# Rotary attention: the late probabilities turned by VectorE in blocks and moved through DRAM, the values product three steps behind the scores

## The chip, the cores and the metric

One Trainium2 chip, one core of it. The metric is the device time of one execution in microseconds (us). The program is one launch that computes a two-layer tower; the change touches one stage of it, the rotary attention of the first layer, which takes some 400 of the 1823 us.

Names: PE is TensorE (matmuls and transposes; PEld are its weight loads), DVE is VectorE, ACT is ScalarE, POOL is GpSimd, SP is SyncE, which here only issues DMAs.

## The reference, cut to what matters

```python
def _L0_attn_ref(x, wq_w, wq_b, wk_w, wk_b, wv_w, wv_b, wo_w, wo_b):
    q = (x @ wq_w + wq_b).reshape(b, l, NH, HD)
    ...
    q = apply_rope(q, pos, ROPE_BASE)
    k = apply_rope(k, pos, ROPE_BASE)
    ...
    scores = jnp.einsum('bnqh,bnkh->bnqk', q, k) / scale
    causal = jnp.tril(jnp.ones((l, l), bool))
    scores = jnp.where(causal, scores, jnp.finfo(scores.dtype).min)
    attn = jax.nn.softmax(scores, axis=-1)
    ctx = jnp.einsum('bnqk,bnkh->bnqh', attn, v)
    ctx = ctx.transpose(0, 2, 1, 3).reshape(b, l, D)
    return ctx @ wo_w + wo_b
...
h = h + _L0_attn_ref(_layernorm(h, axis=-1), ...)
```

Here there are 16 sequences (called batches) of 256 tokens, D is 256, and 16 heads have 16 numbers each. All of it is in float32.

## The kernel before, in words

The stage is `rotary_attention`. Each engine runs a program of its own, written out by hand in the order in which it shall run; semaphores (`need`) hold it where it needs another engine's work. Batches 0, 1 and the last are written out, those between run in a loop on each engine. A batch has four steps (`AS` = 4); a step does four heads (`AG` = 4) for 256 queries. Keys after the query are masked, so of the 2 x 2 squares of 128 x 128 probabilities of a head three are needed: two whose keys are the first 128 tokens (early keys) and one whose keys and queries are the last 128 (late keys).

What one step `g` of batch `b` goes through (step number `s` = 4b + g):

- PE `scores` (L1472, L1476) writes the scores into the PSUM tile `psS`, of which there is only one: the next step's scores wait until DVE has read these.
- DVE `masked` (L1628, L1630) adds the mask, writes `sm` and finds the row maxima. One call does two heads; two calls make a step.
- ACT `exps` (L1756, L1758) writes the probabilities `pr` (two buffers, by step parity).
- PE `p_transposes` turns them, since the values product needs keys on the partitions: X and Y (L1485, L1486) hold the early-key squares of two heads each, Z (L1490) the late-key squares of four heads.
- ACT `p_evac` copies X, Y (L1766, to `pT0`) and Z (L1769, to `pT1`) from PSUM to SBUF.
- PE `pv` (L1504, L1508) multiplies with the values `vpad` into `psA`. Before the change this comes one step behind the scores: during step `g`, after `p_transposes` of step `g`-1.

In each batch there is, beside the four steps: for the next batch DVE `stats` and `normalise` (with POOL's `inverse_deviation` between), PE `x_transposes`, PE `qk_proj` in two halves (L1441), DVE `rotate` in two halves (L1609, L1610), POOL `rope` in two halves (L1380, L1382, L1385), which adds the rotated parts and writes `qpad`, PE `slots` (L1461, units KQ0 to KQ3), which turns `qpad` into the layout of the scores, and DVE's copies of them to `qkT` (L1614); PE `v_proj` and DVE `values`; and for the batch before ACT `context`, POOL `expand`, PE `spread`, DVE `weigh`, PE `out_proj` (L1528, unit O), DVE `residual` (L1647) and, one batch later, `survey` and `survey_end` (statistics for the next stage). PE does both halves of `slots` KQ0 and KQ1 for the next batch in step 3, and they need both halves of `rope`.

All PE results but `psS` and `psA` go through a ring of three PSUM banks. The table `SEATING` gives each unit its bank, in PE's order; a unit can be written when the unit ahead of it in that bank has been read (`claim` waits for `free`).

## Time and profile before

| what | value |
|---|---|
| median of 3 runs (lowest, highest) | 1822.65 us (1822.48, 1822.66) |
| the profiled execution: its time, its span | 1825.04 us, 1823.3 us |
| PE busy in the span | 1675.9 us (92%) |
| DVE, ACT, POOL busy in the span | 1368.6 (75%), 1145.5 (63%), 568.4 us (31%) |
| rotary stage | about 1000 to 1404 us of the span |
| one batch in the loop | 23.53 us |
| granted PE clock, mean of the span | 0.973 of full speed |

A share of the span is an average over six stages with different limits, so that the stage is read by itself: windows, waits and the timeline of single batches. A busy PE is not PE at its peak, since the ends of its matmuls are modelled; how far its starts lie apart says more.

### The profile page before, as it was taken

To read this page: it belongs to the slowest core of one execution; us is meant where nothing else is said; L and a number is where in the kernel's file an instruction comes from. 1 tells how busy PE (TensorE), PEld (TensorE's weight loads), DVE (VectorE), ACT (ScalarE), POOL (GpSimd) and SP (SyncE) were. 2 spreads that over 40 slices of the span, in tenths; PEclk is the share of its full clock that TensorE was granted. 3 is DMA by queue.
4 is the path that set the end of the run, shared out by engine and by line. 5 is a ranking of instruction groups with operands and counts; after the bars stand their busy time and mean duration, and the time that the engine had idled before them with its cause. 6 is when DMAs were issued, how large, how long until landed. Compare 5 with 4: busy or idle time off the path is not lost. (4 is left out here: it accounts for less than half of the span.)

```text
span 1823.3 us, 35565 instructions
## 1 busy us (share of the span) xinstructions
PE 1675.9 (92%) x10639; PEld 1222.0 (67%) x10658; DVE 1368.6 (75%) x4454; ACT 1145.5 (63%) x3232; POOL 568.4 (31%) x866
## 2 busy tenths in 40 slices
PE   5799999999999999999998899999996767999787
PEld 4577777777777777666665576677764336887444
DVE  4578888888888888444142688888885988998786
ACT  2455555555555555422222688988996877885996
POOL 4622333222333221210000333333440503443454
PEclk9899999999999999999999899999998988999999
DMA  5976666666666666240000000000000000000011
GB/s 152 216 222 200 196 196 195 196 188 194 196 197 197 192 195 185 83 159 1 0 1 1 1 2 0 0 0 0 0 0 1 1 1 1 1 1 1 18 36 41
DMA packets 108513, 158.04 MB, mean 87 GB/s; under 512 B 13168, under 2 KB 89456, under 8 KB 108144
## 3 DMA queue, kind: packets, MB, share of 16 engines
q1 hardware_dynamic: 106864, 152.59, 27.9%
q0 software_dynamic: 1536, 4.20, 1.5%
q8 instruction: 40, 0.66, 0.1%
q14 instruction: 73, 0.60, 0.1%
HBM read 87.53 MB, written 69.21 MB: 86 GB/s over the span
## 5 line engine op out<-in xcount | busy, mean ns | idle before, releaser
L573 ACT ACTIVATE t_pr<-t_sm,t_nmx 128x256 f32<-128x256 f32 x512 | 253.3, 496 | 84.2 <-DVE t_nmx L418 84.2
L418 DVE CUSTOM_DVE_ANT_0 t_sm<-t_ring,t_mask 128x256 f32<-128x256 f32 x512 | 181.6, 421 | 118.4 <-PE t_ring L318 94.4
L296 PE MATMUL t_ring<-t_xT,t_wqk 128*128 128x256 f32 x1024 | 233.4, 381 | 0.8 <-ACT t_xT L590 0.8
L296 PEld LDWEIGHTS t_ring<-t_xT,t_wqk 128*128 128x128 f32 x1024 | 195.8, 191 | 27.7 <-ACT t_xT L590 1.1
L436 DVE TENSOR_SCALAR t_pr<-t_pr,t_rsu 128x256 f32<-128x256 f32 x512 | 159.6, 384 | 0.0
L582 ACT ACTIVATE t_at<-t_ring,t_bv 128x256 f32<-128x256 f32 x128 | 53.7, 471 | 166.3 <-PE t_ring L351 166.3
L1008 ACT ACTIVATE m_hid<-m_psH,m_bias 128x512 f32<-128x512 f32 x64 | 44.0, 687 | 175.5 <-PE m_psH L929 175.5
L448 DVE STREAM_TRANSPOSE t_st<-t_pr 128x1024 f32<-128x1024 f32 x124 | 146.5, 1218 | 0.0
L1756 ACT ACTIVATE r_pr<-r_sm,r_nmx 128x256 f32<-128x256 f32 x256 | 130.3, 509 | 14.6 <-DVE r_nmx L1630 14.6
L351 PE MATMUL t_ring<-t_pT,t_vs 128*64 128x256 f32 x1024 | 128.6, 393 | 11.6 <-DMA t_pT<-t_blocks 8.4
L318 PE MATMUL t_ring<-t_qk 64*128 64x256 f32 x1024 | 130.1, 394 | 4.4 <-DVE t_qk L426 2.3
L306 PE MATMUL t_ring<-t_wv,t_xT 128*128 128x256 f32 x512 | 126.6, 390 | 0.0
L1628 DVE CUSTOM_DVE_ANT_0 r_sm<-r_psS,kr_mask 128x256 f32<-128x256 f32 x256 | 106.7, 417 | 24.1 <-PE r_psS L1476 20.9
L929 PE MATMUL m_psH<-m_xT,m_w 128*128 128x512 f32 x256 | 121.2, 596 | 3.4 <-ACT m_xT L1000 3.4
L362 PE MATMUL t_psO<-t_wo,t_at 128*128 128x256 f32 x512 | 122.2, 382 | 0.9 <-ACT t_at L582 0.9
L939 PEld LDWEIGHTS m_psO<-m_w,m_hid 128*128 128x128 f32 x512 | 96.2, 190 | 37.8 <-issue 23.4
L318 PEld LDWEIGHTS t_ring<-t_qk 64*128 64x128 f32 x1024 | 95.5, 190 | 38.6 <-issue 27.0
L939 PE MATMUL m_psO<-m_w,m_hid 128*128 128x256 f32 x512 | 121.2, 380 | 0.0
L646 POOL TENSOR_SCALAR t_rs<-t_mv 128x2 f32<-128x2 f32 x32 | 8.9, 278 | 332.3 <-DVE t_mv L489 232.1
L306 PEld LDWEIGHTS t_ring<-t_wv,t_xT 128*128 128x128 f32 x512 | 95.3, 196 | 23.9 <-issue 16.2
L351 PEld LDWEIGHTS t_ring<-t_pT,t_vs 128*64 128x64 f32 x1024 | 68.6, 138 | 63.1 <-issue 28.8
L362 PEld LDWEIGHTS t_psO<-t_wo,t_at 128*128 128x128 f32 x512 | 97.8, 192 | 14.8 <-ACT t_at L582 1.6
(315 smaller groups left out, 3932.5 us busy)
## 6 DMA issues: line engine op xcount, KB each, us to landing
t_blocks<-t_st SPq DMA_DIRECT2D x496, 128.0 KB, 2.3
t_pT<-t_blocks SPq DMA_DIRECT2D x124, 512.0 KB, 4.2
out_dram<-b_res SPq DMA_DIRECT2D x16, 256.0 KB, 2.1
t_tokb<-in_tok_x_dram SPq DMA_DIRECT2D x16, 128.0 KB, 4.7
m_w<-in_mlp_W_dram SPq DMA_DIRECT2D x2, 1024.0 KB, 8.0
m_braw<-in_ter_w_dram SPq DMA_DIRECT2D x2, 1024.0 KB, 12.2
t_wqk<-in_tok_Wq_dram SPq DMA_DIRECT2D x4, 256.0 KB, 4.2
t_wqk<-in_tok_Wk_dram SPq DMA_DIRECT2D x4, 256.0 KB, 4.9
```

The costliest lines, as they stand in the source:

```text
L296: m = pe.matmul(out[:, i * T:(i + 1) * T], wqk[:, u, j, k, i * P:(i + 1) * P], xT[:, k, :], start=(k == 0), stop=(k == KB - 1))
L306: m = pe.matmul(out[:, t * 2 * P:(t + 1) * 2 * P], xT[:, k, :].rearrange("p (m t) -> p t m", t=NT)[:, t], wv[:, u, k, :], start=(k == 0), ...
L318: m = pe.matmul(outs[h][0][:, t * T:(t + 1) * T], qk[h * DH:(h + 1) * DH, i, 0, t * P:(t + 1) * P], qk[h * DH:(h + 1) * DH, i, 1, :], star ...
L351: m = pe.matmul(out[h * DH:(h + 1) * DH, i * T:(i + 1) * T], vs[:, u, k, c:c + DH], pT[:, u % 2, i, :, k, h * DH:(h + 1) * DH].rearrange(" ...
L362: m = pe.matmul(psO[:, t * D:(t + 1) * D], at[:, i, t * P:(t + 1) * P], wo[:, 2 * u + i, :], start=(u == 0 and i == 0 and t == 0), stop=(u ...
L418: m = dve.tensor_tensor_reduce(sm[:, i, j, :], ps_in[:, t * T:(t + 1) * T], mask[:, par, t, :], -1.0, UNSET, ALU.add, ALU.min, nmx[:, i, j ...
L436: m = dve.tensor_scalar(pr[:, par, i, j, :], pr[:, par, i, j, :], rsu[:, i, j:j + 1], None, ALU.mult)
L448: dve.transpose(st[:, par, i, :, :, :].rearrange("p j k (h a) -> p h j k a", a=32), pr[:, par, i, :, :].rearrange("p h (j b k) -> p (h j) ...
L573: m = nc.scalar.activation(pr[:, par, i, j, :], sm[:, i, j, :], ACT.Exp, bias=nmx[:, i, j:j + 1], scale=-1.0, accum_out=su[:, par, i, j:j ...
L929: m = pe.matmul(psH[:, j % 2, :], w1[:, kb, j * P:(j + 1) * P], xT[:, kb, :], start=(kb == 0), stop=(kb == KB - 1))
L939: m = pe.matmul(psO[:, t, :], hid[:, j % 2, t * P:(t + 1) * P], w2[:, j, :], start=(j == 0 and t % 2 == 0), stop=(j == FB - 1), skip_group ...
L1756: nc.scalar.activation(pr[:, par, h, 0:T], sm[:, par, h, 0:T], ACT.Exp, bias=nmx[:, par, h, 1:2], scale=-1.0, accum_out=su[:, 1, blk, h, f ...
```

## The change

The late-key squares (Z) of all steps but the last two leave PE and ACT. DVE turns them in one instruction per step as 32 x 32 blocks (`late_blocks`, into the new tile `zst`), and SP moves the blocks to where a whole transposition would have put them: four stores to a DRAM tensor `r_late` and one load from it to `pT1`. `z_turned`, `z_parted` and `z_moved` are the semaphores of these three. `late_blocks` of a step stands in DVE's program behind `masked` of the next step.

`pv` comes three steps behind the scores: `pT0` and `pT1` get four buffers, `vpad` two. `context` and `weigh` come later by that, `out_proj` of batch b-2 stands in step 0 of batch b instead of in step 3 of batch b-1, and `residual` with it. The ring is seated anew: Y3 now stands behind QK1 in bank 1. The loop does two batches in each turn.

```diff
-SEATING = (("X0", 0), ("Y0", 1), ("Z0", 2), ("KQ2", 0), ("V", 1),
-           ("X1", 2), ("Y1", 0), ("Z1", 1), ("XT", 2), ("KQ3", 0), ("QK0", 1),
-           ("X2", 2), ("Y2", 0), ("Z2", 1), ("REC", 2), ("QK1", 0),
-           ("X3", 1), ("Y3", 2), ("Z3", 0), ("O", 1), ("KQ0", 2), ("KQ1", 0))
-AHEAD_UNITS = ("XT", "QK0", "QK1", "KQ0", "KQ1")
-BEHIND_UNITS = ("X0", "Y0", "Z0", "REC", "O")
+STEPS = B * AS
+PE_TURNED = STEPS - 2
+SEATING = (("X0", 0), ("Y0", 1), ("Z0", 0), ("KQ2", 2), ("O", 0), ("V", 1),
+           ("X1", 2), ("Y1", 0), ("XT", 1), ("KQ3", 2), ("QK0", 0),
+           ("X2", 1), ("Y2", 2), ("REC", 0), ("QK1", 1),
+           ("X3", 2), ("Y3", 1), ("Z3", 2), ("KQ0", 2), ("KQ1", 1))
...
-        vpad = sb("vpad", [P, 2 * NT, 272], F32)
+        vpad = sb("vpad", [P, 2, 2 * NT, 272], F32)
...
-        pT0 = sb("pT0", [P, AG, T], F32)
-        pT1 = sb("pT1", [P, AG, P], F32)
+        pT0 = sb("pT0", [P, AS, AG, T], F32)
+        pT1 = sb("pT1", [P, AS, QB, AG, 32], F32)
+        zst = sb("zst", [P, 2, QB, AG * 32], F32)
+        late = nc.dram_tensor("r_late", (2, QB, 32, QB, AG * 32), F32, kind="Internal").ap()
...
+            @block.sync
+            def _(sp):
+                for s in range(PE_TURNED):
+                    par, g = s % 2, s % AS
+                    sp.wait_ge(z_turned, s + 1)
+                    need(sp, z_moved, 16 * (s - 1))
+                    for q in range(QB):
+                        sp.dma_start(late[par, :, :, q, :].rearrange("j b c -> b j c"),
+                                     zst[q * 32:(q + 1) * 32, par, :, :]).then_inc(z_parted, 16)
+                    sp.wait_ge(z_parted, 16 * QB * (s + 1))
+                    need(sp, pv_done, s - 3)
+                    sp.dma_start(pT1[:, g, :, :, :].rearrange("p q h a -> p (q h a)"),
+                                 late[par].rearrange("j b q c -> (j b) (q c)")).then_inc(z_moved, 16)
...
-                    out, done = claim("Z%d" % at_step, turn)
-                    for h in range(AG):
-                        m = pe.transpose(out[:, h * P:(h + 1) * P], pr[:, par, h, P:T], ident[:, :])
-                    m.then_inc(done, 1)
...
+                    else:
+                        need(pe, z_moved, 16 * (b * AS + g + 1))
...
-                def batch(b, first, final):
-                    s = b * AS
+                def batch(b, odd, first, final):
+                    s, second = b * AS, isinstance(b, int) and b == 1
                     scores(b, 0)
                     if not first:
                         p_transposes(s - 1, 1, b, 0)
                     slots(b, 2, b)
+                    if not (first or second):
+                        out_proj(b - 2, b)
+                    v_proj(b)
                     if not first:
-                        pv(b - 1, 3, b, 0)
-                    v_proj(b)
+                        pv(b - 1, 1, 1 - odd)
 
                     scores(b, 1)
                     p_transposes(s, 0, b, 1)
...
                     slots(b, 3, b)
                     if not final:
                         qk_proj(b + 1, 0)
-                    pv(b, 0, b, 1)
+                    if not first:
+                        pv(b - 1, 2, 1 - odd)
 
                     scores(b, 2)
                     p_transposes(s + 1, 1, b, 2)
...
                         spread(b - 1, b)
                     if not final:
                         qk_proj(b + 1, 1)
-                    pv(b, 1, b, 2)
+                    if not first:
+                        pv(b - 1, 3, 1 - odd)
 
                     scores(b, 3)
-                    p_transposes(s + 2, 0, b, 3)
-                    if not first:
-                        out_proj(b - 1, b)
+                    p_transposes(s + 2, 0, b, 3, final)
                     if not final:
                         slots(b + 1, 0, b)
                         slots(b + 1, 1, b)
-                    pv(b, 2, b, 3)
+                    pv(b, 0, odd)
...
-                pv(B - 1, 3, B, 0)
+                p_transposes(STEPS - 1, 1, B, 0, True)
+                out_proj(B - 2, B)
+                pv(B - 1, 1, 1)
+                pv(B - 1, 2, 1, True)
+                pv(B - 1, 3, 1, True)
                 spread(B - 1, B)
-                out_proj(B - 1, B)
+                out_proj(B - 1, B + 1)
...
+                def late_blocks(s, par):
+
+                    need(dve, exp_done, 2 * (s + 1))
+                    carried(dve, d_passed)
+                    need(dve, z_parted, 16 * QB * (s - 1))
+                    dve.transpose(zst[:, par, :, :].rearrange("p j (h a) -> p h j a", a=32),
+                                  pr[:, par, :, P:T].rearrange("p h (j b) -> p h j b", b=32)).then_inc(z_turned, 1)
...
+                def batch(b, odd, first, final):
+                    s, late_start = b * AS, isinstance(b, int) and b < 2
                     masked(s, 0, 0)
                     if not first:
                         inverse_sums(b - 1)
                     masked(s, 0, 1)
+                    if not first:
+                        late_blocks(s - 1, 1)
                     if not final:
                         stats(b + 1)
                     slots(b, 2, b)
                     if not final:
                         normalise(b + 1)
-                    values(b)
+                    if not late_start:
+                        residual(b - 2, b)
+                    values(b, odd)
 
                     masked(s + 1, 1, 0)
                     masked(s + 1, 1, 1)
+                    late_blocks(s, 0)
                     slots(b, 3, b)
-                    if not late:
-                        survey(b - 2, b - 1)
+                    if not late_start:
+                        survey(b - 2, b)
                     if not final:
                         rotate(b + 1, 0)
 
                     masked(s + 2, 0, 0)
                     masked(s + 2, 0, 1)
-                    if not first:
-                        weigh(b - 1, b)
-                    if not late:
+                    late_blocks(s + 1, 1)
+                    if not late_start:
                         survey_end(b - 2)
                     if not final:
                         rotate(b + 1, 1)
...
 
                     masked(s + 3, 1, 0)
                     masked(s + 3, 1, 1)
+                    if not final:
+                        late_blocks(s + 2, 0)
                     if not first:
-                        residual(b - 1, b)
+                        weigh(b - 1, b)
                     if not final:
...
-                def p_evac(turn, at_step):
+                def p_evac(b, g, whole=False):
+
+                    turn, at_step = (b, g + 1) if g < AS - 1 else (b + 1, 0)
+                    need(act, pv_done, b * AS + g - 3)
                     for pair, name in ((0, "X%d"), (1, "Y%d")):
...
-                    ps_in, done = emptied("Z%d" % at_step, turn)
-                    nc.scalar.activation(pT1[:, :, :].rearrange("p h t -> p (h t)"), ps_in[:, :], ACT.Copy).then_inc(done, 1)
```

What moves, by the order of the instructions. First PE's rows in the loop at the end of a batch: the last of `p_transposes` of step 3, then what follows up to `pv`. Before:

```order
L1486 MATMUL r_ring<-k_ident,r_pr 128x128
L32 REGISTER_ALU
L1490 MATMUL r_ring<-k_ident,r_pr 128x128 x4
L1528 MATMUL r_ring<-kr_wo,r_at 128x256 x4
L32 ISA
L32 REGISTER_ALU
L1461 MATMUL r_ring<-k_ident,r_qpad 128x128 x4
L32 REGISTER_ALU
L1461 MATMUL r_ring<-k_ident,r_qpad 128x128 x4
L1504 MATMUL r_psA<-r_pT,r_vpad 32x256 x4
L1508 MATMUL r_psA<-r_pT,r_vpad 32x128 x4
```

The same place in the changed kernel (L1503 is Y3, L1478 `slots`, L1528 and L1532 `pv`):

```order
L1502 MATMUL r_ring<-k_ident,r_pr 128x128
L1503 MATMUL r_ring<-k_ident,r_pr 128x128
L32 ISA
L32 REGISTER_ALU
L1478 MATMUL r_ring<-k_ident,r_qpad 128x128 x4
L32 REGISTER_ALU
L1478 MATMUL r_ring<-k_ident,r_qpad 128x128 x4
L32 REGISTER_ALU
L1528 MATMUL r_psA<-r_pT,r_vpad 32x256 x4
L1532 MATMUL r_psA<-r_pT,r_vpad 32x128 x4
```

Z3 (L1490) and `out_proj` (L1528 of the kernel before) no longer stand between Y3 and `slots`.

Second DVE's rows in step 0 of the loop, from `stats` (BN_STATS) to `values` (r_vpad). Before:

```order
L1590 BN_STATS r_st<-H 128x6
L1595 BN_AGGR r_mv<-r_st 128x2 x2
L32 REGISTER_ALU
L1614 COPY r_qkT<-r_ring 128x512
L1601 TENSOR_SCALAR kr_xn<-H,r_mv,r_rs 128x256 x2
L32 ISA
L1619 COPY r_vpad<-r_ring 128x4x8x16
```

In the changed kernel, from `late_blocks` on:

```order
L1668 STREAM_TRANSPOSE r_zst<-r_pr 128x4x4x32
L1619 ISA
L1619 BN_STATS r_st<-H 128x6
L1619 ISA
L1619 BN_STATS r_st<-H 128x6
L1624 BN_AGGR r_mv<-r_st 128x2 x2
L32 ISA
L1643 COPY r_qkT<-r_ring 128x512
L1630 TENSOR_SCALAR kr_xn<-H,r_mv,r_rs 128x256 x2
L1684 ISA
L1684 TENSOR_TENSOR H<-H,r_ring 128x512
L1648 COPY r_vpad<-r_ring 128x4x8x16
```

The transposition stands ahead of `stats`, `residual` (L1684) ahead of `values`.

Third DVE's rows in step 2 of the loop, from the last of `masked` to the second `rotate`. Before:

```order
L1630 ISA r_nmx 128x1
L32 REGISTER_ALU
L1642 TENSOR_TENSOR r_at<-r_cx,r_ring 128x512
L1666 BN_AGGR r_smv<-r_st 128x2 x2
L1670 REGISTER_ALU
L1670 COPY k_mean<-r_smv 128x2
L32 REGISTER_ALU x2
L1609 TENSOR_TENSOR r_t<-r_ring,kr_cosT 128x512
L1610 TENSOR_TENSOR r_t<-r_ring,kr_sinT 128x512
```

In the changed kernel:

```order
L1659 ISA r_nmx 128x1
L32 REGISTER_ALU
L1668 STREAM_TRANSPOSE r_zst<-r_pr 128x4x4x32
L1703 BN_AGGR r_smv<-r_st 128x2 x2
L1707 REGISTER_ALU
L1707 COPY k_mean<-r_smv 128x2
L32 REGISTER_ALU x2
L1638 TENSOR_TENSOR r_t<-r_ring,kr_cosT 128x512
L1639 TENSOR_TENSOR r_t<-r_ring,kr_sinT 128x512
```

A transposition has taken the place of `weigh` (L1642) ahead of `rotate`; `weigh` stands in step 3 now, behind another transposition.

## Rows read from the trace of the kernel before

**Rows 1.** Six batches: length, busy PE, PEld, DVE, ACT, POOL (instructions), clock, DMA share, GB/s.

```profile
1086.24:1227.44 141.20, 137.38 (x1347) 99.32 (x1346) 119.51 (x534) 127.18 (x468) 55.72 (x78) 1.00 0.00 0
```

**Rows 2.** Waits in the same six batches: us in total, times, longest.

```profile
ACT r_pT L1766 <- PE r_ring L1486: 14.0, 24, 0.8
DVE r_sm L1628 <- PE r_psS L1476: 8.4, 18, 0.7
DVE H L1647 <- PE r_ring L1528: 5.8, 6, 1.0
```

**Rows 3.** PE's timeline in one batch: start, us, instruction, idle before it.

```profile
1204.56 0.60 PE L1490 MATMUL r_ring<-k_ident,r_pr 128*128 128x128 f32 x4
1204.99 0.64 PE L1461 MATMUL r_ring<-k_ident,r_qpad 128*128 128x128 f32 x4
1205.94 0.64 PE L1504 MATMUL r_psA<-r_pT,r_vpad 128*32 128x256 f32 x8 [0.32 <-ACT r_pT L1769]
...
1222.73 1.97 PE L1528 MATMUL r_ring<-kr_wo,r_at 128*128 128x256 f32 x8
1224.54 1.04 PE L1461 MATMUL r_ring<-k_ident,r_qpad 128*128 128x128 f32 x8
1225.50 0.64 PE L1504 MATMUL r_psA<-r_pT,r_vpad 128*32 128x256 f32 x8
...
1226.29 0.71 PE L1472 MATMUL r_psS<-r_qkT 32*128 32x256 f32 x8
```

**Rows 4.** DVE's timeline in the same batch.

```profile
1203.91 0.42 DVE L1628 CUSTOM_DVE_ANT_0 r_sm<-r_psS,kr_mask 128x256 f32<-128x256 f32 x1 [0.69 <-PE r_psS L1476]
...
1216.19 0.42 DVE L1628 CUSTOM_DVE_ANT_0 r_sm<-r_psS,kr_mask 128x256 f32<-128x256 f32 x1 [0.25 <-PE r_psS L1476]
...
1219.84 0.69 DVE L1609 TENSOR_TENSOR r_t<-r_ring,kr_cosT 128x512 f32<-128x512 f32 x1 [0.19 <-PE r_ring L1441]
1220.45 0.68 DVE L1610 TENSOR_TENSOR r_t<-r_ring,kr_sinT 128x512 f32<-128x512 f32 x1
...
1227.44 0.43 DVE L1628 CUSTOM_DVE_ANT_0 r_sm<-r_psS,kr_mask 128x256 f32<-128x256 f32 x1 [0.69 <-PE r_psS L1476]
```

**Rows 5.** POOL's timeline in the same batch: first and last instruction of the second rope.

```profile
1221.21 0.73 POOL L1380 TENSOR_TENSOR r_turned<-r_t,kr_rb 128x256 f32<-128x256 f32 x1 [2.41 <-DVE r_t L1610]
...
1222.71 1.27 POOL L1385 TENSOR_TENSOR r_qpad<-r_t,r_turned 128x512 f32<-128x512 f32 x1
```

**Rows 6.** DVE's timeline in the first stage: two block transpositions and what follows.

```profile
408.32 2.36 DVE L448 STREAM_TRANSPOSE t_st<-t_pr 128x1024 f32<-128x1024 f32 x2
410.61 0.82 DVE L426 TENSOR_SCALAR t_qk<-t_ring,t_bq 128x256 f32<-128x256 f32 x2
```

**Rows 7.** DMA issues of the first stage: times, KB each, median us to landing.

```profile
t_blocks<-t_st SPq DMA_DIRECT2D x496, 128.0 KB, 2.3
t_pT<-t_blocks SPq DMA_DIRECT2D x124, 512.0 KB, 4.2
```

**Rows 8.** Timeline of a later stage: PE behind two idle times.

```profile
1732.80 1.59 PE L2542 MATMUL j_T<-k_identb,b_hi 128*128 128x128 bf16 x16 [2.19 <-DVE b_hi L2649]
...
1805.18 1.07 PE L2542 MATMUL j_T<-k_identb,b_hi 128*128 128x128 bf16 x16 [1.90 <-DVE b_hi L2649]
```

**Rows 9.** Windows behind those idle times, and at the rotary stage's start (columns as Rows 1).

```profile
1733.00:1734.00 1.00, 1.00 (x15) 1.00 (x13) 1.00 (x1) 0.00 (x0) 1.00 (x1) 0.58 0.02 8
1805.00:1806.00 1.00, 0.82 (x15) 0.82 (x16) 1.00 (x2) 0.54 (x2) 0.73 (x1) 1.00 0.00 0
1012.00:1014.00 2.00, 1.84 (x8) 1.57 (x8) 0.69 (x1) 0.00 (x0) 0.06 (x1) 0.50 0.00 0
```

**Rows 10.** Timeline of PE and DVE at the rotary stage's start.

```profile
1012.16 1.94 PE L1461 MATMUL r_ring<-k_ident,r_qpad 128*128 128x128 f32 x8 [4.71 <-issue]
...
1014.03 1.24 PE L1472 MATMUL r_psS<-r_qkT 32*128 32x256 f32 x8
...
1015.91 0.42 DVE L1628 CUSTOM_DVE_ANT_0 r_sm<-r_psS,kr_mask 128x256 f32<-128x256 f32 x1 [1.09 <-PE r_psS L1476]
```

More of the change, by code:

```diff
@@ L1257 @@
 RING = 3
-SEATING = (("X0", 0), ("Y0", 1), ("Z0", 2), ("KQ2", 0), ("V", 1),
[3 rows of a table removed]
-AHEAD_UNITS = ("XT", "QK0", "QK1", "KQ0", "KQ1")
-BEHIND_UNITS = ("X0", "Y0", "Z0", "REC", "O")
+STEPS = B * AS
+PE_TURNED = STEPS - 2
+SEATING = (("X0", 0), ("Y0", 1), ("Z0", 0), ("KQ2", 2), ("O", 0), ("V", 1),
[3 rows of a table added]
+TURNS = {"XT": (-1, B - 2), "QK0": (-1, B - 2), "QK1": (-1, B - 2), "KQ0": (-1, B - 2), "KQ1": (-1, B - 2),
+         "X0": (1, B), "Y0": (1, B), "REC": (1, B), "O": (2, B + 1), "Z0": (B, B), "Z3": (B - 1, B - 1)}
 def seats():
     taken, places = [0] * RING, {}
-    for turn in range(-1, B + 1):
+    for turn in range(-1, B + 2):
         for name, bank in SEATING:
-            ahead, behind = name in AHEAD_UNITS, name in BEHIND_UNITS
-            if turn == -1 and not ahead or turn == B and not behind:
-                continue
-            if turn == 0 and behind or turn == B - 1 and ahead:
-                continue
-            taken[bank] += 1
-            places[name, turn] = bank, taken[bank]
-    per = [sum(1 for _, bank in SEATING if bank == i) for i in range(RING)]
-    return places, per
+            low, high = TURNS.get(name, (0, B - 1))
+            if low <= turn <= high:
+                taken[bank] += 1
+                places[name, turn] = bank, taken[bank]
+    return places, [sum(1 for name, bank in SEATING if bank == i and name not in ("Z0", "Z3")) for i in range(RING)]
 SEATS, PER_TURN = seats()
@@ L1487, in p_transposes, with pv @@
                         m.then_inc(done, 1)
-                    out, done = claim("Z%d" % at_step, turn)
-                    for h in range(AG):
-                        m = pe.transpose(out[:, h * P:(h + 1) * P], pr[:, par, h, P:T], ident[:, :])
-                    m.then_inc(done, 1)
-                def pv(b, g, turn, at_step):
+                    if whole:
+                        out, done = claim("Z%d" % at_step, turn)
+                        for h in range(AG):
+                            m = pe.transpose(out[:, h * P:(h + 1) * P], pr[:, par, h, P:T], ident[:, :])
+                        m.then_inc(done, 1)
+                def pv(b, g, odd, whole=None):
                     blk, par = g // 2, g % 2
-                    for name in ("X%d", "Y%d", "Z%d"):
+                    turn, at_step = (b, g + 1) if g < AS - 1 else (b + 1, 0)
+                    for name in ("X%d", "Y%d"):
                         bank, n = seat(name % at_step, turn)
                         need(pe, free[bank], n)
+                    if whole:
+                        bank, n = seat("Z%d" % at_step, turn)
+                        need(pe, free[bank], n)
+                    else:
+                        need(pe, z_moved, 16 * (b * AS + g + 1))
                     if g == 0:
@@ L1522, in out_proj @@
                 def out_proj(b, turn):
-                    bank, n = seat("REC", turn)
+                    bank, n = seat("REC", turn - 1)
                     need(pe, free[bank], n)
@@ L1681, in gates_and_decays, with batch @@
                     dve.reciprocal(k["sig"][:, :], k["isig"][:, :]).then_inc(e_chain, 1)
-                def batch(b, first, final):
-                    s, late = b * AS, isinstance(b, int) and b < 2
+                def batch(b, odd, first, final):
+                    s, late_start = b * AS, isinstance(b, int) and b < 2
                     masked(s, 0, 0)
@@ L1785, in batch @@
                     exps(b, 1)
-                    p_evac(b, 2)
+                    p_evac(b, 1)
                     exps(b, 2)
-                    p_evac(b, 3)
+                    p_evac(b, 2, final)
+                    if not first:
+                        context(b - 1)
                     exps(b, 3)
```

62 lines of the change are left out of this document (34 added, 28 removed).

## The prediction

> **What bounds the kernel now.** I read the busy times of the stage first, then who waits for whom in it, then one batch engine by engine. In six batches of the loop, 141.20 us, so 23.53 a batch, PE is busy 22.90 us a batch (97%), ACT 21.20, DVE 19.92 and POOL 9.29, with PE's clock granted in full [rows 1]. The waits agree: ACT's longest is for PE's transposes (14.0 us in 24 waits), DVE's are for PE's scores (8.4 us, 1.40 a batch) and for `out_proj` (5.8 us, 0.97 a batch) [rows 2]. PE itself waits little; the clearest place is `pv`, which stands behind ACT's copy of Z by 0.32 us [rows 3]. So PE sets the pace, ACT has 2.3 us to spare and DVE 3.61.
>
> One more thing is to be seen at the end of a batch, since it has no wait yet. DVE ends the second `rotate` at 1221.13 (1220.45 and 0.68) [rows 4], POOL's rope runs from there to 1223.98, 2.85 us [rows 5], and only then may PE's `slots` KQ0 begin. It began at 1224.54, and found everything ready: from 1222.73 on PE had `out_proj` to do, 1.81 us [rows 3]. That `out_proj` is what hides the rope.
>
> **The change part by part.** *Off PE and ACT.* Four transposes of Z start 0.43 us before what follows them (1204.56 to 1204.99); four steps make 1.72 us a batch, and the 0.32 of the `pv` behind ACT's copy goes too, as `pv` now uses copies that are three steps old: 2.04 [rows 3]. PE by itself would then need 21.49. ACT loses its copies of Z; it was not the bound and gets further from it.
>
> *Onto DVE.* A block transposition of 128x512 is not in the trace. Two of 128x1024 took 2.29 us up to the next start (408.32 to 410.61), 1.145 each [rows 6]. Half of that is 0.57, the lower end, with no fixed part; the whole duration of a 128x512 instruction is 0.69, the upper end; such instructions start 0.61 apart (1219.84 to 1220.45) [rows 4]. I take 0.60, nearest to the like-sized neighbours. Four a batch are 2.40, so DVE works 22.32 a batch. Of its 3.61 idle, 1.40 is the wait for scores, 0.97 that for `out_proj` and 0.19 one of `rotate` [rows 2, 4]; 1.05 is left, which are waits in DVE's own chain (POOL's powers between `stats` and `normalise`, above all) and stays. The 0.69 ahead of a batch's first `masked` stays too, as these scores need DVE's copy of KQ0 [rows 4]. That makes 22.32 + 1.05 + 0.69 = 24.06: DVE alone, with PE never late, already needs 0.53 more than a batch takes now.
>
> *The order.* `out_proj` leaves step 3 for step 0, where `residual` follows it; `weigh` goes from step 2 to step 3. PE then has nothing between Y3 and `slots`, and the rope is bare. The loop that closes a batch, from scores to the next batch's scores:
>
> - scores to the first `masked`: 1.15 (1226.29 [rows 3] to 1227.44 [rows 4]).
> - first `masked` to the end of the second `rotate`: 17.22 now (1203.91 to 1221.13), less the waits for PE of 0.25 and 0.19 [rows 4], which go with PE's slack; three blocks come in, 1.80; `residual` comes in and `weigh` goes out, two instructions of the size of `rotate`'s, 0.61 each, which cancel: 18.58.
> - the rope: 2.85 [rows 5].
> - KQ0 and KQ1, 0.96, and `pv`, 0.79, which stand ahead of the scores on PE (1224.54, 1225.50, 1226.29) [rows 3].
>
> The sum is 24.33, 0.80 more than 23.53. The DVE sum of 24.06 lies below it, so this loop is the bound, not DVE's queue. It begins with 1.15, where the fourth block, `weigh` and the copies of KQ0 and KQ1 lie beside the rope and cost nothing; were the rope quicker, they would be the 24.06.
>
> *What PE does meanwhile.* Y3 takes the bank that QK1 held, so it starts when `rotate` ends; four transposes last 0.60 as Z's do [rows 3]; then PE stands until the rope is done: 2.85 less 0.60, 2.25 us of idle in each batch. Elsewhere in this trace such idle time has a price. After 2.19 us of it [rows 8] the granted clock was 0.58 in the stretch from 1733, a mean of its two levels, 2.4 and 1.2 GHz; after 1.90 us it was still 1.00 [rows 8, 9]. PE was busy before each, as it will be here. 2.25 lies beyond the one that cost. At half clock, as at the stage's start [rows 9], the eight transposes of KQ0 and KQ1 last 1.94 [rows 10] against 1.04 [rows 3], 0.90 more; scores to `masked` take 1.88 (1014.03 to 1015.91) [rows 10] against 1.15, 0.73 more; `pv` has no such row, and I put 0.6 on its 0.79 by the ratio of these two. All three are on the loop: 2.2 if the fall comes before PE resumes, 0.73 if it comes just ahead of the scores. I take the middle, 1.45, in two batches of three, since 2.25 is only a little past the bracket of 1.90 and 2.19: 0.97 a batch.
>
> The Trainium skill (TensorE: Matmul & The Clock Gate, section on HAM oscillation) also warns of loops in which the array waits in every turn, but takes only longer waits than 2.25 us for harmful. By it the clock would stay, and the time be that of the first rival below. The 2.19 us of this trace speaks against that limit, and I follow the trace.
>
> *The DMAs.* SP issues five a step in a stage where it had none. A store of 128 KB landed in 2.3 us and a load of 512 KB in 4.2, in a stage with busy queues [rows 7]; these are half as large. With the four stores in flight together the way takes 6.5 us, one after another 13.4. The turned block is ready one and a half to two steps behind its scores and needed at the end of the third step, so at 24.33 / 4 = 6.1 a step there are some ten to twelve us. I take the 6.5: hidden. At 13.4 PE would wait about 1.2 to 3 us a batch.
>
> *The ends.* In batches 0 and 1 DVE has no `residual`, `survey` or `survey_end`, so that they get shorter; the stage's end gets an `out_proj` (1.81) and two `pv` (0.79 each) more in a row, 3.4 [rows 3]. I set these against each other as +1.5, give or take 3. The larger memset of `vpad` lies on POOL before PE needs it.
>
> **The sum.** (0.80 + 0.97) x 13 batches (2 to 14) + 1.5 = 24.5. The profiled execution took 1825.04 us for a span of 1823.3; it becomes 1849.5. The runs shown have a median of 1822.65, 2.4 lower, so 1847.
>
> **The rivals.**
>
> 1. *The clock holds.* Same loop without falls: 0.80 x 13 + 1.5 = 11.9, so 1834.5. For it: 2.25 is close to the bracket, and PE is busy on both sides. Against: the 2.19.
> 2. *The rope stays hidden* and DVE's queue is the bound, 24.06: 0.53 x 13 + 1.5 = 8.4, so 1831. It needs a rope of 0.27 us less, or Y3 and KQ0 later than I think for another reason. With blocks of 0.57 it is 0.12 a batch less, with 0.69 rival 1 is 0.27 more.
> 3. *Faster: the blocks fill DVE's idle time* (3.61 is more than 2.40) and PE sets the pace at 21.49: -2.04 x 13 + 1.5 = -25, so 1798. This decides if DVE no longer waits for scores at all and the rope is ready when PE comes. Against it: the waits that would have to vanish are not PE's doing; a batch's first scores need DVE's own copies.
> 4. *No change*: DVE's sum is too high by half a us a batch, and the loop closes at about 23.5: 1823 to 1826.
> 5. *The way through DRAM is late* by 1.2 us or more in each batch, on top of my sum: 1863 or more. The slack of about two steps speaks against.
>
> **How the numbers follow.** Forecast 0.43, rival 1 0.20, rival 2 0.13, rival 3 0.10, rival 4 0.07, rival 5 0.07. The forecast is that of the likeliest, 1847, whose own range is 1840 to 1854 (falls in a third of the batches to nearly all). 1824 to 1858 takes in the forecast with falls in every batch, rivals 1 and 2 and about half of 4, and leaves out rivals 3 and 5. A measurement of this kernel can tell about 0.2%, 3.6 us: slower than that 0.83, faster 0.10, within 0.07.
>
> **What would show it.** A batch of 24.3 us or more between first `masked` starts. PE idle of about 2.2 us ahead of the KQ0 transposes, released by POOL's last rope instruction. DVE busy about 22.3 a batch, its blocks 0.60 apart from what follows. Granted clock below 1.00 in windows of the loop, with KQ0, `pv` or the scores stretched. No wait of `pv` for a DMA. Wrong I would be if PE shows no idle time ahead of KQ0, if the blocks take much less than 0.57, or if `masked` is found waiting for scores in the middle of a batch.

## The result, and the profile after

The changed kernel takes 1851.49 us (median of 4 runs, 1849.71 to 1852.34); the kernel before, beside it, 1822.66 us (4 runs). The ratio is 1.0152, 95% interval 1.0134 to 1.0170: slower by 29 us. The profiled execution took 1851.22 us for a span of 1849.3; by the traces the span grew by 26.1.

A batch is measured from one `inverse_sums` on DVE (the reciprocal of `r_su`) to the next. Batches 2 to 14 took 23.53 us each before; they now take 24.41 in five cases and 25.3 to 25.95, 25.67 in the mean, in eight. The mean is 25.19. Windows of the changed kernel answer to [rows 1]: first the thirteen batches together, then two long ones and a short one (columns: length, busy PE, PEld, DVE, ACT, POOL, granted clock, DMA share, GB/s).

```profile
1062.70:1390.12 327.42, 289.27 (x2704) 199.97 (x2703) 287.76 (x1210) 254.65 (x962) 120.27 (x169) 0.96 0.30 85
1062.70:1088.43 25.73, 22.73 (x212) 15.76 (x210) 22.22 (x96) 19.71 (x75) 9.24 (x13) 0.93 0.31 84
1088.43:1114.23 25.80, 22.79 (x210) 15.55 (x208) 22.12 (x96) 19.53 (x75) 9.24 (x13) 0.93 0.32 92
1114.23:1138.64 24.41, 21.40 (x212) 14.92 (x210) 22.11 (x94) 19.73 (x76) 9.25 (x13) 1.00 0.29 76
```

The long batches are those whose clock is below 1.00. In a short one PE is busy 21.4 us of 24.4, where it was 22.9 of 23.5; DVE is busy 22.1, where it was 19.9. DVE has the higher share now.

PE's timeline at the end of a short batch answers to [rows 3] (start, us, instruction, idle before it):

```profile
1333.96 0.27 PE L1503 MATMUL r_ring<-k_ident,r_pr 128*128 128x128 f32 x1
1336.34 1.09 PE L1478 MATMUL r_ring<-k_ident,r_qpad 128*128 128x128 f32 x8 [2.10 <-POOL r_qpad L1402]
1337.36 0.64 PE L1528 MATMUL r_psA<-r_pT,r_vpad 128*32 128x256 f32 x8
...
1338.15 0.71 PE L1489 MATMUL r_psS<-r_qkT 32*128 32x256 f32 x8
```

and at the end of a long one, with the clock around it:

```profile
1083.02 1.97 PE L1478 MATMUL r_ring<-k_ident,r_qpad 128*128 128x128 f32 x8 [2.10 <-POOL r_qpad L1402]
1084.91 1.08 PE L1528 MATMUL r_psA<-r_pT,r_vpad 128*32 128x256 f32 x8
...
1086.15 0.71 PE L1489 MATMUL r_psS<-r_qkT 32*128 32x256 f32 x8
```

```profile
1080.00:1082.00 2.00, 0.71 (x5) 0.42 (x4) 2.00 (x16) 1.73 (x6) 1.78 (x3) 1.00 0.24 66
1082.00:1084.00 2.00, 0.98 (x5) 0.99 (x6) 1.48 (x6) 2.00 (x10) 1.71 (x3) 0.62 0.58 159
1084.00:1086.00 2.00, 2.00 (x21) 1.17 (x19) 1.38 (x2) 1.53 (x8) 0.08 (x1) 0.53 0.32 80
```

PE has nothing to do for 2.10 us ahead of `slots` KQ0 in both. In this long batch the clock is near half when PE resumes, so that the eight transposes take 1.97 in place of 1.09 us and `pv`'s first half 1.08 in place of 0.64; the scores are at full speed again. Three of the eight long batches are of this kind, 25.84 us in the mean. In the other five (25.56) the clock falls only one us or more after PE resumes, as behind the `slots` that began at 1108.76, and `pv` and the scores are slow instead:

```profile
1108.80:1109.80 1.00, 1.00 (x12) 0.83 (x12) 0.76 (x2) 1.00 (x5) 0.72 (x2) 0.99 0.46 147
1109.80:1111.80 2.00, 2.00 (x21) 1.09 (x24) 0.94 (x2) 1.48 (x8) 0.02 (x1) 0.50 0.38 102
```

The last of the eight, batch 14, fell behind a shorter idle time, 1.88 us.

DVE's timeline in the short batch that ends at 1339.31 answers to [rows 4]:

```profile
1314.89 0.42 DVE L1657 CUSTOM_DVE_ANT_0 r_sm<-r_psS,kr_mask 128x256 f32<-128x256 f32 x1 [0.99 <-PE r_psS L1493]
...
1317.32 0.71 DVE L1668 STREAM_TRANSPOSE r_zst<-r_pr 128x512 f32<-128x512 f32 x1
1317.95 0.71 DVE L1619 BATCH_NORM_STATS2 r_st<-H 128x6 f32 x2
...
1320.32 0.73 DVE L1630 TENSOR_SCALAR kr_xn<-H,r_mv,r_rs 128x256 f32 x2 [0.67 <-POOL r_rs L1375]
...
1331.89 0.17 DVE L1707 COPY k_mean<-r_smv 128x2 f32 x1 [0.22 <-DVE r_smv L1703]
...
1332.70 0.68 DVE L1639 TENSOR_TENSOR r_t<-r_ring,kr_sinT 128x512 f32<-128x512 f32 x1
1333.29 0.41 DVE L1657 CUSTOM_DVE_ANT_0 r_sm<-r_psS,kr_mask 128x256 f32<-128x256 f32 x1
...
1337.03 1.29 DVE L1643 COPY r_qkT<-r_ring 128x512 f32<-128x512 f32 x2 [0.24 <-PE r_ring L1478]
1339.31 0.42 DVE L1657 CUSTOM_DVE_ANT_0 r_sm<-r_psS,kr_mask 128x256 f32<-128x256 f32 x1 [0.99 <-PE r_psS L1493]
```

From the first row to the last is one batch. The four waits behind the first row are all that the profile lists of DVE's idle time in it: 0.67, 0.22, 0.24 and 0.99, 2.12 us. The other 22.30 of 24.42 are its own work, with some 0.2 us of shorter gaps. Between the first `masked` and the second `rotate` it does not wait for PE: 0.67 is for POOL's powers and 0.22 for its own `survey_end`. From the end of `rotate` (1333.38) DVE works without a pause until 0.24 us before the copy of KQ0, in the time of POOL's rope, which PE spends idle.

The DMAs of the change, by the page (times, KB, median us to landing), answer to [rows 7]:

```profile
r_late<-r_zst SPq DMA_DIRECT2D x248, 64.0 KB, 1.8
r_pT<-r_late SPq DMA_DIRECT2D x62, 256.0 KB, 2.6
```

**Where the 26.1 us went.** Batches 2 to 14: 13 x 1.65 = 21.5, of which 13 x 0.88 is the longer batch at full clock and 8 x 1.26 the fallen clock. The rest is 4.6: the stage's first `inverse_sums` 0.6 later, the first batch 1.7 shorter, the drain 6.7 longer and the stages behind it 1.0 shorter. The drain is counted from the end of batch 14 to the next stage's first matmul on PE (`j_P`), 1369.75 to 1404.99 before. After, it is 1390.12 to the row of `j_P` below. First the last `out_proj` before, then three rows after, then PE's clock in twelve us after:

```profile
1395.08 3.65 PE L1528 MATMUL r_ring<-kr_wo,r_at 128*128 128x256 f32 x8 [0.92 <-DVE r_at L1642]
```

```profile
1415.56 3.75 PE L1552 MATMUL r_ring<-kr_wo,r_at 128*128 128x256 f32 x8 [0.78 <-ACT r_pT L1818]
...
1423.55 1.97 PE L1552 MATMUL r_ring<-kr_wo,r_at 128*128 128x256 f32 x8 [1.03 <-DVE r_at L1679]
1432.08 0.37 PE L1950 MATMUL j_P<-k_ident,q_top 128*1 128x128 f32 x1 [6.56 <-DVE q_top L2068]
```

```profile
1408.00:1420.00 12.00, 9.18 (x45) 5.89 (x48) 1.70 (x3) 6.25 (x21) 0.61 (x1) 0.50 0.08 23
```

The added `out_proj`, the first of the two, takes 3.75 us at half clock, where the second takes 1.97 at full. But the last `out_proj` before was slow as well, 3.65, so how much of the 6.7 is due to the clock stays open.

### The profile page after: what moved, and what is told of

Same layout as the page of the kernel before. It is cut to its first block and busy times, and to the rows that moved or that the text cites. A ratio compares the mean times of both kernels' runs of the same rounds, so it can differ in the third digit from the quotient of the medians.

```text
span 1849.3 us, 35537 instructions
## 1 busy us (share of the span) xinstructions
PE 1667.5 (90%) x10410; PEld 1205.1 (65%) x10410; DVE 1402.6 (76%) x4516; ACT 1120.9 (61%) x3170; POOL 568.4 (31%) x866
## 5 line engine op out<-in xcount | busy, mean ns | idle before, releaser
L1814 ACT ACTIVATE r_pT<-r_ring 128x512 f32<-128x512 f32 x128 | 71.7, 595 | 68.5 <-PE r_ring L1503 68.3
```

## The experiments

The theory from the prediction: the loop through DVE's work, POOL's rope, `slots` and the scores, with the rope bare since `out_proj` no longer covers it on PE, sets 24.3 to 24.4 us, and PE's idle time there brings the clock down. Two rivals are to be told from it: DVE's own queue sets the batch and the rope does not count, or the order, and not the blocks, makes it longer. Ratios are to the kernel before, run beside each. In some runs the stage ahead ended several us earlier or later (PE's first `slots` of the rotary stage began between 1011.2 and 1020.8), so the length of a batch tells more than the total.

| run | us, median | ratio, 95% interval | a batch (2 to 14), us | clock there |
|---|---|---|---|---|
| changed kernel | 1851.49 | 1.0152 (1.0134, 1.0170) | 25.19 | 0.96 |
| PE kept busy | 1839.16 | 1.0077 (1.0050, 1.0105) | 24.35 | 1.00 |
| `pv` ahead of `slots` | 1835.39 | 1.0063 (1.0041, 1.0085) | 24.13 | 1.00 |
| before + blocks | 1838.67 | 1.0074 (1.0052, 1.0095) | 24.43 | 1.00 |
| order alone | 1855.18 | 1.0174 (1.0147, 1.0200) | 25.35 | 1.00 |
| no DMAs (part of the work left out) | 1854.48 | 1.0155 (1.0126, 1.0183) | 25.58 | 0.94 |
| no blocks (part of the work left out) | 1818.97 | 0.9962 (0.9951, 0.9972) | 22.94 | 1.00 |
| two blocks, `pv` first | 1846.83 | 1.0124 (1.0107, 1.0141) | 24.85 | 1.00 |
| one block, `pv` first | 1846.96 | 1.0125 (1.0108, 1.0141) | 24.74 | 1.00 |
| order + `v_proj` moved | 1849.37 | 1.0122 (1.0096, 1.0149) | 24.71 | 1.00 |
| two blocks, `v_proj` moved | 1833.01 | 1.0039 (1.0019, 1.0059) | 23.65 | 1.00 |
| one block, `v_proj` moved | 1837.03 | 1.0058 (1.0036, 1.0080) | 24.09 | 1.00 |
| two blocks, refined | 1819.82 | 0.9988 (0.9976, 0.9999) | 23.15 | 1.00 |

**PE kept busy under the rope.**

```diff
+FILL = 17
...
+                    out, done = claim("KQ%d" % g, turn)
+                    if g == 0:
+                        for i in range(FILL):
+                            pe.transpose(out[:, i % 4 * P:(i % 4 + 1) * P], ident[:, :], ident[:, :])
                     need(pe, qk_ready, NT * (b + 1))
-                    out, done = claim("KQ%d" % g, turn)
```

> The changed kernel with one addition: ahead of PE's wait for the next batch's rope, 17 transposes of the identity that nobody reads, into the bank that the next slots overwrite, so that PE is not idle there. Nothing else moves. Theory (the loop through POOL's rope sets 24.4 us per batch, and PE's idle time of 2.1 us costs the rest by bringing the clock to half in 8 of 13 batches): the 2.1 us idle goes, the granted clock stays at 1.00 through the batches, every batch takes 24.42 us as the five undisturbed ones did, about 8 x 1.25 = 10 us less: 1841 us. Rival (the long batches come from something else, such as the moves through DRAM arriving late or VectorE's added work): batches of 25.3 to 25.9 us stay, 1849 to 1853 us. Second rival (the added transposes lie on the path): 1855 us or more.

Every batch from 2 to 13 took 24.35 to 24.38 us. The window of all thirteen (PE's busy time includes the added work):

```profile
1061.79:1378.40 316.61, 302.96 (x2927) 216.26 (x2925) 287.54 (x1210) 255.78 (x963) 120.51 (x169) 1.00 0.31 87
```

The theory's clock part is shown: with PE busy the clock holds, the long batches go and the short ones stay. From 25.19 to 24.35 are 0.84 us a batch, 11 us in all.

**Blocks alone, in the order of before.** `late_blocks` is added to the kernel before at the changed kernel's places, into an unread buffer; PE still turns Z, `out_proj` still stands ahead of `slots`.

```diff
+                    late_blocks(s, 0)
...
+                    need(act, z_turned, s - 1)
```

> The kernel before, with only VectorE's part of the change added: the four block transposes per batch are made at the places of the change, into a buffer that nobody reads, and the exponentials wait for them as in the change. PE still turns the late probabilities itself, and nothing goes through DRAM. Theory (VectorE's four instructions of 0.60 us lie in the loop of a batch, three of them between the slots and the rope): the loop is about as long as in the changed kernel or at least VectorE's sum of 24.06 us, so the batch grows by 0.5 to 0.8 us and the time to 1829 to 1834 us; out_proj still lies under the rope, so the clock stays at 1.00. Rival (the blocks fit into VectorE's idle time, and the loss is due to the new order alone): 1822 to 1824 us. Second rival (PE waits long enough that the clock falls here too): 1840 us or more.

```profile
1065.87:1383.51 317.64, 302.71 (x2914) 214.02 (x2912) 287.57 (x1212) 278.76 (x1015) 120.31 (x169) 1.00 0.00 0
```

A batch takes 24.43 us, the changed kernel's 24.41, though PE does 2 us more and is covered. DVE's rows of one batch, then PE's at its end:

```profile
1211.37 0.42 DVE L1630 CUSTOM_DVE_ANT_0 r_sm<-r_psS,kr_mask 128x256 f32<-128x256 f32 x1 [0.98 <-PE r_psS L1478]
...
1229.19 0.68 DVE L1612 TENSOR_TENSOR r_t<-r_ring,kr_sinT 128x512 f32<-128x512 f32 x1
...
1233.53 1.29 DVE L1616 COPY r_qkT<-r_ring 128x512 f32<-128x512 f32 x2 [0.24 <-PE r_ring L1463]
1235.81 0.42 DVE L1630 CUSTOM_DVE_ANT_0 r_sm<-r_psS,kr_mask 128x256 f32<-128x256 f32 x1 [0.98 <-PE r_psS L1478]
```

```profile
1232.85 1.09 PE L1463 MATMUL r_ring<-k_ident,r_qpad 128*128 128x128 f32 x8 [0.41 <-POOL r_qpad L1387]
...
1234.65 0.71 PE L1474 MATMUL r_psS<-r_qkT 32*128 32x256 f32 x8
```

DVE waits 0.24 and 0.98, as in the changed kernel, and `slots` waits for the rope here too, 0.41 us behind the end of `out_proj`. The batch grew by 0.90, a little more than the theory's 0.5 to 0.8, and the total by more than its 1829 to 1834 us. So the blocks by themselves make the batch as long, and with them in place it does not matter for the length where `out_proj` stands. They do it through the prediction's loop. Its stretches, in us, from the rows shown and the traces of these runs (the last two are told below):

| from, to | forecast | before | changed, short batch | before + blocks | `pv` ahead | no blocks |
|---|---|---|---|---|---|---|
| first `masked`, end of `rotate` | 18.58 | 17.22 | 18.49 | 18.50 | 18.49 | 16.98 |
| end of `rotate`, `slots` KQ0 | 2.85 | 3.41 | 2.96 | 2.98 | 2.98 | 2.97 |
| `slots` KQ0, scores | 1.75 | 1.75 | 1.81 | 1.80 | 1.51 | 1.81 |
| scores, next first `masked` | 1.15 | 1.15 | 1.16 | 1.16 | 1.16 | 1.14 |
| sum | 24.33 | 23.53 | 24.42 | 24.44 | 24.14 | 22.90 |

Before the change `slots` came 0.56 us later than the rope allowed, as PE was behind. With the blocks the loop closes in both orders: `slots` start 0.13 us behind the rope's end, and DVE waits for KQ0.

**`pv` ahead of `slots`.**

```diff
+                    pv(b, 0, odd)
                     if not final:
                         slots(b + 1, 0, b)
                         slots(b + 1, 1, b)
-                    pv(b, 0, odd)
```

> The changed kernel with pv(b, 0) issued ahead of the next batch's two slots in the last step instead of behind them: 0.8 us of work for PE lies under POOL's rope again, as out_proj did before the change. Theory (the loop through the rope sets the batch because the cover was taken away): PE's idle time ahead of the slots falls from 2.1 to about 1.3 us, the clock falls less often or not at all, and the pace comes down towards the sum of VectorE's work, 24.06 us: 13 x (25.19 - 24.1 to 24.4) = 10 to 14 us less, 1837 to 1841 us. Rival (VectorE's queue alone sets the pace at its present 24.4): clock at 1.00, 24.4 us per batch, 1841 us. Second rival (the idle time is given by the rope's own start, so that pv only fills idle time and the loop is as long): 24.4 us per batch or more, 1841 to 1851 us.

```profile
1225.89 1.09 PE L1478 MATMUL r_ring<-k_ident,r_qpad 128*128 128x128 f32 x8
...
1227.40 0.71 PE L1489 MATMUL r_psS<-r_qkT 32*128 32x256 f32 x8 [0.42 <-DVE r_qkT L1643]
```

```profile
1226.58 1.29 DVE L1643 COPY r_qkT<-r_ring 128x512 f32<-128x512 f32 x2 [0.25 <-PE r_ring L1478]
1228.56 0.42 DVE L1657 CUSTOM_DVE_ANT_0 r_sm<-r_psS,kr_mask 128x256 f32<-128x256 f32 x1 [0.69 <-PE r_psS L1493]
```

24.13 us: the wait for the scores is 0.69 where it was 0.99, since `pv` no longer stands between the slots and them, and the clock holds. This is near DVE's sum of the prediction, 24.06, and still 0.60 above the kernel before. But DVE still waits 0.25 for KQ0, whose `slots` start as the rope ends, so it is the loop, 0.30 shorter behind `slots`, and not DVE's queue alone that gives the length.

**No blocks, and no DMAs.** In the first, SP's program and `late_blocks` are taken out of the changed kernel; in the second, SP's program alone. `pT1` holds zeros, so that both leave the late-key part out of the values product.

> The changed kernel with VectorE's four block transposes and the DMAs left out, and PE's work as in the change (the late half of the probabilities is left out of the values product, which reads zeros). Theory (VectorE's 0.60 us per block is in the loop three times, and its sum falls from 24.06 to 21.66 us): the loop is 24.4 - 1.8 = 22.6 us, PE's own work 21.5 us and its idle time ahead of the slots about 1 us, so the clock holds: 22.6 us per batch, 13 x 0.9 = 12 us below the kernel before plus 3 to 5 us at the ends, 1812 to 1816 us. Rival (the new order by itself is slow, as the run with the order alone suggests, where a batch took 25.36 us on 23.5 us of PE's work, 1.8 us of waits on top): 21.5 + 1.8 = 23.3 us per batch, 1823 us. Second rival (PE's idle time ahead of the slots does not depend on VectorE's blocks): 24.4 us, 1838 us or more.

> The changed kernel with its five DMAs per step left out: VectorE still makes all blocks, and nothing waits for a transfer; the values product reads zeros in place of the late half of the probabilities that went through DRAM, so that part of the computation is left out. Theory (the transfers are three steps ahead of their reader and cost nothing; the loop through VectorE and the rope and the fallen clock cost everything): the batches stay at 24.4 us where the clock holds and 25.3 to 25.9 us where it falls, 1846 to 1852 us, as the changed kernel. Rival (the transfers, their share of the DMA engines or the short wait of PE's weight load for them are part of the loss): 24.0 us per batch or less, 1840 us or less.

```profile
1061.83:1360.02 298.19, 272.60 (x2707) 193.22 (x2705) 259.50 (x1160) 252.12 (x963) 120.31 (x169) 1.00 0.00 0
```

```profile
1221.27 0.43 DVE L1644 CUSTOM_DVE_ANT_0 r_sm<-r_psS,kr_mask 128x256 f32<-128x256 f32 x1 [0.99 <-PE r_psS L1480]
...
1237.57 0.68 DVE L1626 TENSOR_TENSOR r_t<-r_ring,kr_sinT 128x512 f32<-128x512 f32 x1
...
1241.22 1.09 PE L1465 MATMUL r_ring<-k_ident,r_qpad 128*128 128x128 f32 x8 [1.66 <-POOL r_qpad L1388]
...
1243.03 0.71 PE L1476 MATMUL r_psS<-r_qkT 32*128 32x256 f32 x8
```

```profile
1085.22:1109.64 24.42, 21.41 (x211) 14.82 (x209) 22.13 (x96) 19.69 (x75) 9.25 (x13) 1.00 0.00 1
1109.64:1134.99 25.35, 22.34 (x205) 15.37 (x204) 22.12 (x94) 19.22 (x74) 9.25 (x13) 0.93 0.00 0
```

Without the blocks (the window and the rows under it) the batch falls to 22.94, 1.47 less than the changed kernel's short ones, between the theory's 22.6 and its rival's 23.3; PE idles 1.66 us ahead of `slots`, and the clock holds. Only the stretch ahead of the rope got shorter, by 1.51: three blocks left it. The fourth left too, from beside the rope, and the stretches there are as long as in the changed kernel. Were DVE's queue the bound, that one would have counted as well. Without the DMAs (the last two windows) a short batch is 24.42 as with them, and the total no smaller. The way through DRAM costs nothing here. That run had two short batches and eleven long ones, which puts its 1854.48 us above the 1846 to 1852 of its theory.

**The order alone.** All Z on PE (`ON_DVE` lists the steps whose Z goes to DVE), no blocks, no DMAs, the ring seated for it:

```diff
+ON_DVE = ()
...
-           ("X3", 2), ("Y3", 1), ("Z3", 2), ("KQ0", 2), ("KQ1", 1))
+           ("X3", 2), ("Y3", 1), ("Z3", 2), ("KQ0", 1), ("KQ1", 2))
...
-                    if whole:
+                    if whole or g not in ON_DVE:
```

> The new order alone: the values product three steps behind the scores, out_proj and residual moved as in the change, two copies of the values, but all late probabilities turned by PE and evacuated by ScalarE as before; VectorE makes no blocks and nothing goes through DRAM. Theory (the loop is lengthened by VectorE's blocks, the order only takes its cover away): without three blocks of 0.60 us the loop is 24.4 - 1.8 = 22.6 us, below PE's own 23.5 us, so the batch stays at 23.5 to 23.7 us and the time at 1823 to 1828 us. Rival (the new order by itself leaves the rope uncovered): PE waits ahead of the slots and the batch takes 24.4 us or more, 1834 us or more.

PE's waits in ten batches (us in total, times, longest):

```profile
PE r_ring L1471 <- POOL r_qpad L1395: 7.3, 10, 0.7
PE r_ring L1495 <- ACT r_pr L1800: 5.1, 9, 0.6
PE r_ring L1451 <- ACT r_xT L1785: 3.4, 10, 0.3
PE r_ring L1501 <- ACT r_pT L1811: 2.5, 10, 0.3
```

The theory missed: 25.35, not 23.5 to 23.7. 1.8 us of waits stand on top of PE's 23.5, 0.73 of them for the rope. The rival's forecast, 24.4 or more, is met: the bare rope costs where PE has all the work, though it is less than half of the waits.

**The order with cover.** `v_proj` and `values` of the next batch go ahead of the next `slots`:

```diff
                     if not final:
+                        v_proj(b + 1)
                         slots(b + 1, 0, b)
```

> The run with the order alone once more (all late probabilities turned by PE, no DRAM), but the values projection of the next batch is made ahead of the next slots in the last step, and evacuated by VectorE there, instead of in the next batch's first step: 1.9 us of PE's work lies under POOL's rope again. Without it a batch took 25.36 us: 23.5 us of PE's work and 1.9 us of waits (0.73 for the rope, 0.57 for the exponentials behind the slots, the rest for evacuations). Theory (the order is slow because the last step has too little work for PE once out_proj is gone): the waits for the rope and for the exponentials go, 23.6 to 24.2 us per batch, 1826 to 1836 us. Rival (the waits belong to the new order as such, or to the banks it uses): 25.0 us or more per batch, 1850 us or more.

24.71, 0.64 less: the waits for the rope and for the exponentials went, and other waits of 0.3 each for evacuations of the banks came. The result lies between the two forecasts. How much of the remaining 1.2 is the new order and how much the bank table, which had to be written anew with it, stays open.

**Part of the steps on VectorE.** In the first two, PE turns two or three of the four steps, `pv` stands ahead of `slots`, and the drain's `out_proj` ahead of the last transposes; in the next two, `v_proj` lies under the rope instead, and the block of the second step, where DVE makes it, stands behind `rotate`.

> A version half way: VectorE makes the blocks of two of the four steps of a batch (the second and third), PE turns the other two; pv(b, 0) goes ahead of the next slots, and in the drain behind the last batch the second-to-last batch's output projection and residual go ahead of the last transposes. Sums per batch: PE 21.5 + 2 x 0.51 = 22.5 us, VectorE 21.66 + 2 x 0.60 = 22.9 us. Theory (the batch is the larger sum where PE has work under the rope): about 23.0 to 23.2 us per batch, clock at 1.00, 13 x -0.4 = -5 us and 2 to 4 us at the ends: 1818 to 1822 us, the kernel before or a little under it. Rival (waits between engines add to PE's sum as in the run with the order alone): 23.8 to 24.3 us per batch, 1828 to 1836 us.

> As the version half way, but VectorE makes the blocks of one step of four (the third) and PE turns three. Sums per batch: PE 21.5 + 3 x 0.51 = 23.0 us, VectorE 21.66 + 0.60 = 22.3 us. Theory (the larger sum): 23.1 to 23.3 us per batch, 1820 to 1824 us. Rival (waits between engines on top of PE's sum, 1.0 to 1.8 us): 24.0 to 24.8 us per batch, 1831 to 1842 us, more than with two blocks on VectorE.

> The version half way (VectorE makes the blocks of the second and third step of a batch, PE turns the other two) with the values projection of the next batch ahead of the next slots as in the run above, pv(b, 0) behind the slots as in the change, and the block of the second step made behind the rotation. Before, with pv(b, 0) ahead of the slots instead, a batch took 24.86 us, 1.4 us of it a wait of that product for ScalarE's copy of the context. Theory (with cover under the rope and no wait for the copy the batch comes to the larger sum, VectorE's 22.9 us, plus some tenths): 23.0 to 23.5 us, 1817 to 1826 us. Rival (waits for evacuations and exponentials remain): 24.0 to 24.9 us, 1830 us or more.

> As the run above with one step of four on VectorE (the third). Larger sum: PE's 23.0 us. Theory: 23.1 to 23.6 us per batch, 1818 to 1827 us. Rival (waits remain): 24.0 us or more, 1830 us or more.

The first two missed the theory by 1.4 us a batch and more, and their totals came out beyond the rival's too. `pv` ahead of `slots` waits for ScalarE's copy of the context, 1.4 us a batch; the row is of the version with two blocks, eleven batches:

```profile
PE r_psA L1537 <- ACT r_cx L1836: 15.7, 11, 1.4
```

With `v_proj` as cover the batches are 23.65, a little above the theory's 23.0 to 23.5, and 24.09, which is the rival's; both totals, 1833.01 and 1837.03 us, lie where the rivals had them. With two blocks none stands ahead of `rotate` any more: that stretch of the loop is 16.44 us, and what is longer lies behind it, 3.34 to `slots` and 2.71 from there to the scores. One block is slower than two: its PE has 0.5 us more to do, and the waits stand on top. The profiled execution of one block was its slowest, 1847.2, as the stage ahead ended late.

**Two blocks, refined.** The block of the third step goes behind the copies of the slots on DVE, `pv(b-1, 2)` ahead of `qk_proj`.

```diff
-                    if not final:
-                        late_blocks(b, 2, odd)
...
                         values(b + 1, 1 - odd)
                         slots(b + 1, 0, b)
                         slots(b + 1, 1, b)
+                        late_blocks(b, 2, odd)
```

> The version with two of four steps on VectorE and the values projection under the rope, with two instructions moved: VectorE makes the block of the third step behind the copies of the next slots, where it was idle for 1.15 us, instead of ahead of the copy of the values; and pv(b-1, 2) goes ahead of the query and key projection that waits for ScalarE's copy. In the run before, a batch took 23.64 us, with waits of PE of 0.73 us (the second slots, for the copy of the values) and 0.39 us (the projection, for ScalarE's copy) in it. Theory (PE's sum of 22.5 us and its waits set the batch): both waits go, 22.6 to 23.1 us per batch, 13 x -0.4 to -0.9 = 5 to 12 us below the kernel before. Rival (VectorE, with 21.2 us of work and its own waits, paces the loop at the present 23.6 us and the waits only go elsewhere): 23.4 to 23.7 us, the time of the kernel before or 2 us more.

```profile
1065.95:1366.95 301.00, 291.74 (x2810) 203.43 (x2808) 275.06 (x1186) 266.11 (x989) 120.45 (x169) 1.00 0.16 46
```

```profile
1248.68 0.70 DVE L1677 STREAM_TRANSPOSE r_zst<-r_pr 128x512 f32<-128x512 f32 x1
1249.92 0.42 DVE L1664 CUSTOM_DVE_ANT_0 r_sm<-r_psS,kr_mask 128x256 f32<-128x256 f32 x1 [0.54 <-PE r_psS L1499]
```

The block now lies in the wait for the scores, of which 0.54 is left. 23.15 us a batch, just above the theory's 22.6 to 23.1 and 0.38 below the kernel before. The stretch from `slots` to the scores is 2.32 where it was 2.71, and the others are as they were or 0.1 shorter. The total is 1819.82 us against 1823.27 in the medians, less than the theory's 5 to 12 us below; the ratio is 0.12% under one, with an interval that just excludes no change. That is smaller than the 0.2% that a measurement of this kernel tells surely.

## Why the prediction was right or wrong

The time, 1847 forecast and 1851.5 measured, the sign and the bound were right; one reason, that the bare rope makes the loop the bound, did not hold, and two terms were mis-sized. Step by step:

- **Off PE and ACT**: right. PE by itself was put at 21.49; it is busy 21.4 in a short batch.
- **Onto DVE**: right, a little high. A block starts 0.63 us before what follows it (forecast 0.60); DVE is busy 22.1 (22.32).
- **The loop is the bound, not DVE's queue**: right. The stretches of a short batch come within 0.11 us of the forecast ones, 24.42 in all for 24.33. DVE does not wait for PE between the first `masked` and `rotate`, and behind it waits 0.24 for KQ0, which waits for the rope. Its queue alone would need less than a batch takes: an estimate from the waits shown is 22.30 + 0.67 + 0.22 and the 0.69 of the run with `pv` ahead, 23.9. So rival 2, with the rope hidden, was not what happened; that the run with `pv` ahead came near its 24.06 is chance.
- **The order lays the rope bare**: as a reason for the longer loop this failed. `out_proj` was to hide the rope; with the blocks in the old order, where it still stands ahead of `slots`, the loop is as long, 24.43, and PE still waits 0.41 for the rope. What the sum adds for the loop is the three blocks ahead of the rope; the order adds PE's idle time, and in the changed kernel's loop that costs through the clock alone.
- **PE's idle time**: right in place and releaser, 2.10 for 2.25 forecast.
- **The clock**: the mechanism was right, shown by the run in which PE is kept busy. Two batches of three were forecast at 1.45 each; 8 of 13 fell, at 1.26: 0.77 a batch, not 0.97. The share was near by luck, as the bracket behind it did not hold: batch 14 fell after 1.88 us, less than the 1.90 that had cost nothing, and five of thirteen batches kept their clock, all after 2.10.
- **The DMAs**: right, hidden.
- **The ends**: mis-sized, +4.6 for +1.5. The drain was priced at 3.4 and grew by 6.7. The order makes most of that: the drain is 35.2 us before, 36.3 with blocks in the old order, 40.8 in the new order without blocks and 42.0 in the changed kernel. How much is waits and how much the clock was not told apart.

The sum was 24.5 and came out as 26.1: 1.5 too much for the batches (23.0 against 21.5), 3.1 too little for the ends. That the two partly cancel is luck.

The Trainium skill (TensorE: Matmul & The Clock Gate, section on HAM oscillation) takes only idle times of the array longer than this one for harmful. The trace does not agree: the clock fell to half in seven of the twelve batches with 2.10 us of it, and in the one batch with 1.88.

## What to carry to other kernels

Before work is moved from the bounding engine to one with idle time, follow the loop through all engines that closes from one turn to the next. DVE had 3.6 us of idle time and got four instructions of 0.6, but three of them stood ahead of the rope, on that loop, and the batch grew by 0.88. Where two engines trade, a part may do, put where it is off the loop: two blocks of four, one behind `rotate` and one in the wait for the scores, with `v_proj` under the rope, gave 23.15 where all four gave 24.41 and none 23.53. Idle time of an engine off the bound can still cost through its clock; a few idle instructions on PE took 11 us back.
